# Selective scan on Trainium2: TensorE turns each chunk of u straight into both partition halves

**Profile.** How to read it: one execution, slowest core, us unless ns; L and a number is a source line. 1 busy time by engine, 2 the same in 40 slices (tenths; PEclk the granted TensorE clock), 3 DMA queues, 4 the chain that set the end, 5 groups by cost and what they waited for, 6 DMA issues and landing times.

```text
span 1653.6 us, 37470 instructions; the slowest of 8 cores (1600.5 to 1653.6 us)
## 1 busy us (share of the span) xinstructions
PE 1481.9 (90%) x15232; PEld 1099.1 (66%) x15232; DVE 1073.1 (65%) x1596; ACT 717.9 (43%) x1686; POOL 694.3 (42%) x708
## 2 busy tenths in 40 slices
PE   6999996499999989879989999947899999997998
PEld 6778742256569855569988787314564895554998
DVE  3311359869865479997344214697898753999862
ACT  3344135457633247633123441543576423774320
POOL 6000116439654139954210001262695730896440
PEclk9999779699975799975569999977999859998655
DMA  4000000000000000010010000000000000000001
GB/s 73 1 1 1 1 0 0 1 2 3 3 1 1 1 1 3 3 39 1 10 29 2 1 1 1 0 0 1 2 3 2 1 1 1 3 3 1 2 1 38
DMA packets 12550, 10.11 MB, mean 6 GB/s; under 512 B 11552, under 2 KB 12128, under 8 KB 12256
## 3 DMA queue, kind: packets, MB, share of 16 engines
q1 hardware_dynamic: 11184, 7.42, 2.0%
q10 hardware_dynamic: 1200, 0.30, 0.1%
HBM read 4.57 MB, written 3.15 MB: 5 GB/s over the span
## 4 chain that ended last, share of the span: by engine, by line
PE 73%; DVE 20%; issue 3%; ACT 2%; POOL 1%; DMA 1%; DVEq 1%; POOLq 0%; ACTq 0%; SPq 0%; PEldq 0%
PE bank L862 8%; DVE arena L1391 8%; PE bank L847 8%; PE bank L812 6%; PE bank L632 6%; PE bank L644 6%; PE bank L784 5%; PE bank L761 4%; PE bank L878 4%; PE bank L799 4%; PE bank L727 3%; PE bank L715 3%; PE bank L612 3%; DVE arena L1521 2%; PE bank L620 2%
## 5 line engine op out<-in xcount | busy, mean ns | idle before, releaser
L1219 POOL TENSOR_TENSOR arena<-wsuf,arena 128x192 f32<-128x192 f32 x256 | 208.7, 833 | 181.4 <-ACT wsuf L1057 177.8
L1219 POOL TENSOR_TENSOR arena<-ecum,arena 128x192 f32<-128x192 f32 x256 | 168.0, 663 | 162.5 <-PE bank L847 155.9
L1471 DVE TENSOR_TENSOR r<-a,tri 128x768 f16<-128x768 f16 x256 | 209.5, 820 | 0.5
L862 PE MATMUL bank<-arena 96*96 96x64 f32 x1024 | 199.9, 346 | 5.5 <-DVE arena L1539 5.5
L847 PE MATMUL bank<-cst,arena 128*96 128x64 f32 x1024 | 197.3, 342 | 3.4 <-POOL arena L1219 3.1
L1539 DVE TENSOR_TENSOR arena<-arena,cst 96x192 f32<-96x192 f32 x256 | 131.0, 526 | 97.6 <-PE bank L862 87.2
L862 PEld LDWEIGHTS bank<-arena 96*96 96x96 f32 x1024 | 177.6, 259 | 6.6 <-DVE arena L1539 6.4
L847 PEld LDWEIGHTS bank<-cst,arena 128*96 128x96 f32 x1024 | 175.0, 255 | 7.2 <-POOL arena L1219 5.4
L1077 ACT ACTIVATE arena<-bank 128x384 f32<-128x384 f32 x256 | 126.0, 492 | 98.7 <-PE bank L784 98.5
L1130 ACT ACTIVATE arena<-bank 96x128 f32<-96x128 f32 x256 | 69.4, 273 | 223.5 <-PE bank L847 223.4
L812 PE MATMUL bank<-arena 128*32 128x64 f32 x3072 | 162.9, 290 | 0.0
(11 more groups left out here) (176 smaller groups left out, 2741.4 us busy)
## 6 DMA issues: line engine op xcount, KB each, us to landing
arena<-in_x SPq DMA_DIRECT2D x2, 1536.0 KB, 11.3
out<-arena SPq DMA_DIRECT2D x8, 384.0 KB, 2.8
cst<-in_consts SPq DMA_DIRECT2D x1, 483.0 KB, 4.6
wbc<-in_wbc SPq DMA_DIRECT2D x1, 192.0 KB, 6.2
arena<-in_W2T ACTq DMA_DIRECT2D x1, 144.0 KB, 5.6
w1t<-in_W1T SPq DMA_DIRECT2D x1, 144.0 KB, 12.4
arena<-in_W ACTq DMA_DIRECT2D x1, 144.0 KB, 12.6
wtok<-in_wtok SPq DMA_DIRECT2D x1, 114.0 KB, 6.4
```

The lines of the kernel that those rows point to most:

```text
L862: i = mm(y_bank(q)[:, g, k, :], hbd[0:C, c % 4, g, :], ch[0:C, c % 4, g, :], start=True, stop=True, skip_group_check=True)
L1219: return tt(dst[:, c % ring].rearrange("p r (d n) -> p r d n", d=2), rc(weight)[:, one(c), :].rearrange("p c r -> p (c r)").unsqueeze(2) . ...
L1471: v.tensor_tensor(r16[:, c % 2].rearrange("p k (t r) -> p k t r", r=R), a16[:, :, R * c:R * c + R].unsqueeze(2).broadcast_to((128, 2, Q, R ...
```

**Old kernel.**

- time, median of 3 runs: 1666.32 us (1665.29 to 1695.37)
- profiled execution: 1655.38 us, span 1653.6 us on the slowest core
- spans of the eight cores: 1600.5 to 1653.6 us
- mean granted TensorE clock of the cores: 0.837 to 0.870
- busy: TensorE, VectorE, ScalarE, GpSimd: 90%, 65%, 43%, 42%
- busy of 10 us in 375 to 385 us (`o = 0`): TensorE, VectorE, ScalarE, GpSimd: 10.00, 10.00, 7.26, 9.84 us
- busy of 10 us in 640 to 650 us (`o = 1`): the same: 9.21, 10.00, 7.35, 10.00 us
- granted clock in both of those stretches: 1.00

**Computes.**

```python
xi = silu(depthwise_conv3x3(x @ w_in) + b_conv)          # 64 x 64 positions, 192 channels
xs = cross_scan(xi)      # 4 sequences: rows, columns, and both reversed; L = 4096
x_dbl = einsum('blkd,kcd->blkc', xs, x_proj_weight)
dts, Bs, Cs = split(x_dbl)                               # R = 6 heads, N = 16 states
us = xs.reshape(B, L, K * R, 32)
dt = softplus(dts + dtb); decay = exp(dt * As); xu = dt[..., None] * us
h_t = decay_t * h_(t-1) + xu_t * B_t ;  y_t = sum_n(h_t * C_t)
out = layernorm(merge(ys + us * Ds)) @ w_out ;  x = x + out
```

**Change tried.** The transposes of the doubled copy become plain fp32 products with the identity as the moving operand: for each half g of the channels and each partition half d, 64 columns of u are the stationary operand and 96 columns of the identity move. They read u itself, which for `o = 1` means elements 64 apart. The doubled copy and its semaphore are gone; its room in SBUF stays reserved.

```diff
-        ud = take(4 * HALF * 2 * Q, ring_at0).rearrange("p (s g k t) -> p s g k t", s=4, g=HALF, k=2)
+        take(4 * HALF * 2 * Q, ring_at0)
...
                     def turn_u(c):
 
-                        pe.wait_ge(uc_ready, n0 + (c + 1))
                         reuse(pe, up_ready, n0, c, 2)
                         apart(pe)
                         for g in range(HALF):
-                            i = nc.tensor.transpose(bank[c % 2][:, g * C:(g + 1) * C],
-                                                    ud[0:C, c % 4, g].rearrange("p k t -> p (k t)"), ident(C))
+                            for d in range(2):
+                                i = mm(bank[c % 2][Q * d:Q * d + Q, g * C:(g + 1) * C], chunk_of_u(g, c)[0:C], ident(C), start=True, stop=True)
                         i.then_inc(ut_ready, 1)
...
-                    def copy_u_twice(c):
-                        reuse(act, ut_ready, n0, c, 4)
-                        ac(ud[0:C, c % 4], chunk(u4, o, c).unsqueeze(2).broadcast_to((C, HALF, 2, Q)),
-                           ACT.Copy).then_inc(uc_ready, 1)
...
-                    for c in range(2):
-                        copy_u_twice(c)
...
-                    skewed([(2, copy_u_later), (0, decay), (0, keep_sums), (-3, state_in), (-5, keep_inner)])
+                    skewed([(0, decay), (0, keep_sums), (-3, state_in), (-5, keep_inner)])
```

More of the change, by code:

```diff
@@ L310, in build @@
         fwd_scanned, fwd_masked = sem("fwd_scanned"), sem("fwd_masked")
-        uc_ready = sem("uc_ready")
         tok_ready, tok_out = sem("tok_ready"), sem("tok_out")
@@ L1042, in _ @@
                     ph.end()
-                    for c in range(2):
-                        copy_u_twice(c)
-                    def copy_u_later(c):
-                        if c >= 2:
-                            copy_u_twice(c)
                     act.wait_ge(abs_ready, img * 2 + (o + 1))
```

**Effect.** Slower: a run takes 4.0% more time than it did.

The kernel after the change takes 1729.85 us (median; 1718.62 to 1747.45), the one before 1665.80 us beside it. The ratio is 1.040, with a 95% interval of 1.028 to 1.052: slower by some 66 us. The ratio leaves out executions in which the cores of one die were slowed down, such as the one of 1747.45 us. The spans of the profiled executions are 1653.6 and 1727.7 us, 74.1 us apart, with mean granted TensorE clocks of 0.837 and 0.846 on their slowest cores, so the clock is not what was lost.

The account below looks back on a forecast made before the run. TensorE was taken to bound the row order, and TensorE with some waits for a fully busy VectorE the column order. Rows 8, columns 21, less 3 at stage heads gave 26 us more, about 1692 us; predicted 1691, range 1670 to 1715.

Parts of the forecast that it names:

- The bound: Scan chunks: TensorE paces the row order at 1.37 us; ScalarE's copy, 0.41 to 0.65 us a chunk, delays nobody.
- The head of each stage: Start of each scan stage: dropping two copies ahead of the softplus returns up to 1 us, some 3 us over four.
- The eight matmuls themselves: The turn's fp32 products: 0.047 us each with neighbouring elements, 0.38 us a chunk; 0.079 us each at the stride, 0.63 us.
- The step that failed: Row order: eight matmuls at the token products' rate replace 0.32 us of transposes, 0.06 us more a chunk, 8 us over 128.
- The column order: Column chunks: TensorE needs 0.31 us more, partly absorbed by waits for VectorE; 0.14 to 0.20 us a chunk, 18 to 26 us.
- The case named for 1711 us: Column order: waits for VectorE stay beside 1.68 us of TensorE, costing 0.31 us a chunk, 40 us; no separate chance given.

**Why the prediction was wrong: a second switch of tile shape in each chunk, and neither of the two was priced.**

The main cause of the loss is that TensorE, which set the pace in the row order and had few waits left in the column order, got more to do for each chunk of 64 positions: it now works without a gap, at 1.63 us a chunk in the row order and 1.92 us in the column order, against 1.37 us of its work before. The four scan stages grew from 363.7 to 436.3 us, 72.6 us, which is all but 1.5 us of what the span of the profiled run grew by.

The forecast was 1691 us, 1.6% slower, range 1670 to 1715; measured were 1729.85 us against 1665.80, 4.0% slower by the ratio of the runs. The direction was right, the size was not. In what follows "the turn" is the work that brings a chunk of u onto the partitions: two fp32 transposes before, four fp32 half products (eight matmuls in the trace) after. Point by point:

- **The bound.** That TensorE sets the pace in the row order, and that nobody waits for ScalarE's copy, was right. With the half products reading the copy, the row stages took 100.4 us; without the copy, 100.4 to 100.5 us. With whole transposes that read u directly and no copy, the kernel took 1.000 times the time before (0.997 to 1.004).
- **The head of each stage.** Up to 1 us a stage, 3 us in all, was to come back from the copies that stood ahead of the softplus. It did not: in the profile before the two copies end at 351.16 us, VectorE's last step ahead of the softplus ends at 351.65 us and ScalarE's exponential starts at 351.68 us, so nothing waited for the copies.
- **The eight matmuls themselves.** They were priced from the token products, an earlier stage's products of the same form, at 0.047 us each, 0.38 us a chunk. Issued twice, they cost 0.041 us each with neighbouring elements, 0.33 us, and 0.075 us each at the stride of 64 elements, where 0.079 was foreseen. This step held, and slightly on the high side. The token products follow products of the full array, so their 1.20 us for 32 matmuls most likely holds a switch too: (1.20 - 0.15) / 32, scaled from 76 to 96 columns, is 0.041 us, an estimate from those rows.
- **The step that failed: the switches of tile shape.** The turn was taken as a steady stream, and the decay exponents, which come right behind it, were left at 0.33 us. But the inner products ahead of the turn use tiles of 32 columns, the change's turn tiles of 64 columns, and the decay exponents the whole array. Before, the switch out of the small tiles was paid once, inside the transposes' 0.32 us: with the decay exponents put ahead of them, the transposes took 0.17 us and the decay exponents 0.43. The change pays it on the way into the turn (0.48 - 0.33 = 0.15 us) and a second time on the way out, at the decay exponents, the products that form the decays' exponents, which went from 0.33 to 0.43 us with their code untouched. With plain fp32 products of full width in place of the half products they were back at 0.33 us. The comparison of a stream's 0.38 us, almost free of a switch, with the transposes' 0.32 us, which held one, gave 0.06 us more a chunk; measured are 0.16 and 0.10, together 0.26 us. That is 16.6 us over the 64 chunks of a row stage, of which 14.7 us showed; TensorE had next to no waits there to give up: its matmuls stood idle for VectorE for 1.2 us in the stage before, and for none after. In the two row stages the loss is 29.4 us where 8 were forecast.
- **The column order.** 0.31 us more of TensorE was forecast, of which waits for VectorE would take up a part, leaving 0.14 to 0.20 us a chunk. TensorE got 0.45 us more in the turn and 0.10 us more in the decay exponents, 35 us over the 64 chunks of a stage. The waits for VectorE ahead of the decay exponents fell in the first column stage from 8.0 us to none for the matmuls and from 11.3 to 0.7 us for the loads, so that part of the argument held, but the waits could take up only what was there, some 14 us a stage (35.2 - 21.6). The two stages grew by 43.2 us together where 18 to 26 were forecast. The case named for 1711 us gave the column order 40 us, close to the 43.2 us, but by luck: it had 0.31 us a chunk with all of it kept, and measured are 0.55 us with 0.34 kept.

The 72.6 us divide by the run in which the half products read ScalarE's copy: the form (fp32 half products and the second switch) makes the row stages 14.7 us longer each and the column stages about 5.6 us (96.1 to 101.7), 41 us in all; the stride makes the column stages another 16.0 us longer each, 32 us. The same stride under whole transposes cost at most some 6 us a stage. There the chain of waits still ran mostly through VectorE, and the turn's rise from 0.32 to 0.48 us could go into TensorE's waits, which fits; that this is the whole reason is argued and not shown.

The Trainium skill, "TensorEngine Tiling (Array Packing)", Key Properties, says that "Changing tiling mode (not just tile) drains the TensorE"; the runs here agree so far as each such change that could be singled out cost time, 0.10 to 0.17 us. The same page, Restrictions, lists the fp32 transpose mode among what column tiling disables; no run here tried it. The Trainium skill, "Advanced Engine Details and Errata", SBUF Cachelines, says that accesses which each fall in another 16-byte line are slower; the trace agrees for the stationary load, with 0.075 us a matmul at 64 elements apart against 0.041 us for neighbours.

**What to carry to other kernels.**

Before work is moved from one engine to another, it pays to see whether the one that receives it has room; here ScalarE was freed of 0.41 to 0.65 us a chunk that nobody waited for, and TensorE, the bound, paid 0.26 us in the row order and 0.55 us in the column order. The waits of the receiving engine are that room, stage by stage: some 14 us were taken up in a column stage of this kernel, 2 us in a row stage. When a TensorE operation is priced from a steady stream elsewhere in the trace, its neighbours have to be looked at too: count the changes of tile shape around it, before and after, and charge each one to whatever follows it. Here a chunk had two before (out of the tiles of 32 columns, and back into them at the state terms) and three after. The old operation's own row may hold such a switch, and comparing it with a stream's rate then hides a part of the cost.

**What the runs showed of the hardware.**

- A switch from tiles of 32 columns to the whole array cost the fp16 decay exponents 0.10 us (0.33 to 0.43 us) and the fp32 transposes 0.15 us (0.17 to 0.32 us); from tiles of 64 columns to the whole array it cost the decay exponents 0.10 us; from tiles of 32 to tiles of 64 columns it cost 0.15 to 0.17 us.
- Behind a turn of the same tile shape the loads of the decay exponents' stationary operand started 0.22 us ahead of the turn's end, behind half tiles 0.07 us ahead of it. The prices come near the length of the first load behind the switch: 0.10 us beside a load of 95 to 100 ns, 0.15 us beside loads of 142 ns (transposes) and 137 ns (half products). So a likely reading is that a switch keeps the first load from running under the work ahead. No run tests that by itself, and at the stride, where the load's median is 251 ns, the fixed part was 0.17 us.
- An fp32 transpose stands as one matmul in the trace, and 32 of them with 128 stationary columns follow each other at (705.4 - 702.8) / 31 = 0.084 us. These are the rows of the kernel before, after the first column stage (count, ns shortest/median/longest, first and last start):

```profile
L825 PEld LDWEIGHTS bank<-cst,xT x32: 139/142/144, 702.8 to 705.3; 96*128 96x128 f32 x32
L825 PE MATMUL bank<-cst,xT x32: 246/246/305, 702.8 to 705.4; 96*128 96x96 f32 x32
```

- The plain fp32 product of the same shape stands as two matmuls. Two of them, four matmuls, took 0.62 us with the switch where two transposes took 0.32, and 1.04 us at the stride. Split over half tiles they took 0.48 and 0.77 us, so the halves do run side by side, and it is not the tiling by itself that loses.
- At the stride of 64 elements the stationary load takes longer in every form, by its median: 312 ns against 189 for 128 columns in the full-width products, 223 to 236, by stage, against 142 in the transposes, and 251 against 137 for 64 columns in the half products.
